# Four-batch attention with ternary feed-forward: residual added to the score diagonal, five banks in the opening, causal mask on GpSimd after the split

## The edit

The residual Q is no longer added as a tensor of its own. x is only centred and split (`x_hi`, `x_lo`); the row factor `rstd` of the key tile goes into the scores when they are copied and split, and VectorE adds `gain` = sqrt(var + eps) + 1 times the identity to the diagonal block in PSUM, so that the attention product holds both residuals but for the mean. ScalarE copies `ps_att` plus the mean to `z`, and VectorE makes both halves of `u` from it. The causal mask moves behind the split, to GpSimd, which multiplies the diagonal blocks of `a_hi` and `a_lo` in SBUF. The scale of the normalised row is no longer applied before quantising; GpSimd computes a floor for the row maximum in its place. The opening items take five banks, three of them built up chunk by chunk; the loads come in another order; the weights are prepared during the first batch; GpSimd splits all later context units instead of two in eight. The order of work is written out for all four batches, with no hardware loop.

```diff
-ITEMS = ([(j, P * j, HALF) for j in range(HT - 1)] + [(HT - 1, HALF - P, HALF + P)]
-         + [(j, HALF, L) for j in range(HT - 1)] + [(HT - 1, HALF + P, L)] + [(j, P * j, L) for j in range(HT, NT)])
+POOL_CONSTS = 7
...
+ITEMS = [(0, 0, HALF), (1, P, HALF), (2, 2 * P, HALF), (0, HALF, L), (3, 3 * P, HALF + P),
+         (1, HALF, L), (2, HALF, L), (3, HALF + P, L), (4, HALF, L), (5, HALF + P, L), (6, HALF + 2 * P, L), (7, HALF + 3 * P, L)]
 NI = len(ITEMS)
...
@@ -220,11 +216,15 @@
             half, c = divmod(n, NC)
             return c, slice(HALF * half, HALF * half + HALF)
-        def item_parts(k):
+        first_banks = [*ps_item, ps_ut, ps_had, ps_ffn]
+        def item_parts(b, k):
             _, first, end = ITEMS[k]
             cols = slice(item_base(k), item_base(k + 1))
-            return ps_item[k % 2][:, 0:end - first], a_hi[:, cols], a_lo[:, cols]
+            at_start = isinstance(b, int) and b == 0 and k < EARLY
+            ps = first_banks[k] if at_start else ps_item[k % 2]
+            return ps[:, 0:end - first], a_hi[:, cols], a_lo[:, cols]
...
                         for n in range(NC * s, NC * s + NC):
                             load_kt(b + 1, n)
                     if not last and s < NT:
...
+                    sp.wait_ge(y_done, NT * b + NT)
+                store_y(b, NT - 1)
             for n in range(NC):
                 load_kt(0, n)
-            sp.dma_start(ident[:], ident_in).then_inc(const_in, 16)
-            sp.dma_start(had[:], had_in).then_inc(const_in, 16)
-            sp.dma_start(mask[:], mask_in).then_inc(const_in, 16)
             load_x(0, 0)
-            for k in range(2):
-                load_w(k)
             for n in range(NC, NU):
                 load_kt(0, n)
-            for k in range(2, NC):
+            sp.dma_start(mask[:], mask_in).then_inc(mask_in_sem, 16)
+            sp.dma_start(ident[:], ident_in).then_inc(ident_in_sem, 16)
+            for j in range(1, 5):
+                load_x(0, j)
+            sp.dma_start(had[:], had_in).then_inc(had_in_sem, 16)
+            for k in range(NC):
                 load_w(k)
-            load_x(0, 1)
-            for j in range(2, NT):
+            for j in range(5, NT):
                 load_x(0, j)
-            with sp.Fori(0, B - 1) as b:
...
+            for b in range(B):
+                batch(b, b == B - 1)
...
+            def first_items():
+                for c in range(NC):
+                    pe.wait_ge(kt_hi_done, c + 1)
+                    for k in range(3):
+                        j, first, end = ITEMS[k]
+                        nc.tensor.matmul(item_parts(0, k)[0], kt_hi[:, c, P * j:P * j + P], kt_hi[:, c, first:end],
+                                         start=(c == 0), stop=False)
+                    pe.wait_ge(kt_lo_done[0], c + 1)
+                    for k in range(3):
+                        j, first, end = ITEMS[k]
+                        nc.tensor.matmul(item_parts(0, k)[0], kt_hi[:, c, P * j:P * j + P], kt_lo[:, c, first:end],
+                                         start=False, stop=False)
+                        last = nc.tensor.matmul(item_parts(0, k)[0], kt_lo[:, c, P * j:P * j + P], kt_hi[:, c, first:end],
+                                                start=False, stop=(c == NC - 1))
+                        if c == NC - 1:
+                            last.then_inc(item_done, 1)
...
-                for n in range(*steps):
...
             def batch(b, last):
-                for s in range(SLOTS):
-                    total = 3 * (s + 1)
-                    cuts = (total - sum(CUTS), total - CUTS[1], total) if 2 <= s < NT else (total, total, total)
-                    if s == 0:
-                        attention(b, s, (0, total))
-                    front(b, FRONT_A[s], last)
-                    if 0 < s < NT:
-                        attention(b, s, (0, cuts[0]))
-                    if 1 <= s <= NT:
-                        transpose_u(b, s - 1)
-                    if s == NT and last:
-                        hadamard(b, s - 1)
-                    if 2 <= s < NT:
-                        attention(b, s, (cuts[0], cuts[1]))
-                    if s >= 2:
-                        transpose_q(b, s - 2)
-                    if 2 <= s < NT:
-                        attention(b, s, (cuts[1], cuts[2]))
-                    front(b, FRONT_B[s], last)
-                    if 1 <= s < NT or (s == NT and not last):
-                        hadamard(b, s - 1)
-                    if s >= 2:
-                        ffn(b, s - 2)
-            for k in range(4):
-                item(0, k)
-            for k in range(4, EARLY):
...
+                item(b, 7)
+                attention(b, 1, 0, 6)
+                if first:
+                    pe.wait_ge(ident_in_sem, 16)
+                transpose_u(b, 0)
+                item(b, 8)
+                if first:
+                    pe.wait_ge(had_r_done, 4)
+                hadamard(b, 0)
+                transpose_u(b, 1)
+                item(b, 9)
+                attention(b, 2, 0, 3)
+                transpose_q(b, 0)
+                attention(b, 2, 3, 9)
+                if first:
+                    weight_row()
+                hadamard(b, 1)
+                if first:
+                    weight_transposes()
+                else:
+                    ffn(b, 0)
+                for i in range(3, 5):
+                    transpose_u(b, i - 1)
+                    item(b, i + 7)
+                    if first and i == 3:
+                        pe.wait_ge(wt_copied, 2)
+                        ffn(b, 0)
+                    attention(b, i, 0, i + 1)
+                    transpose_q(b, i - 2)
+                    attention(b, i, i + 1, 3 * i + 3)
+                    hadamard(b, i - 1)
+                    ffn(b, i - 2)
+                for i in range(5, NT):
+                    attention(b, i, 0, 2)
+                    transpose_u(b, i - 1)
+                    attention(b, i, 2, 2 + i)
+                    transpose_q(b, i - 2)
+                    attention(b, i, 2 + i, 3 * i + 3)
+                    hadamard(b, i - 1)
+                    ffn(b, i - 2)
...
                 if has_diagonal(k):
-                    act.wait_ge(masked, diagonals_before(b, k) + 1)
+                    act.wait_ge(diag_done, diagonals_before(b, k) + 1)
                 else:
                     act.wait_ge(item_done, NI * b + k + 1)
-                nc.scalar.copy(hi, ps).then_inc(item_hi, 1)
...
+            def centre_hi(b, i):
+                act.wait_ge(neg_mean_done, NT * b + i + 1)
+                nc.scalar.activation(x_hi[:, i, :], x_raw[:, i, :], ACT.Identity,
+                                     bias=neg_mean[:, i:i + 1]).then_inc(x_hi_done, 1)
+            def keep_z(b, i):
+                act.wait_ge(att_done, NT * b + i + 1)
+                if not (isinstance(b, int) and b == 0 and i < 4):
+                    act.wait_ge(y_done, NT * b + i - 3)
+                nc.scalar.activation(z[:, i % 4, :], ps_att[i % 2][:], ACT.Identity, bias=mv[:, i, 0:1]).then_inc(z_done, 1)
...
+                    split_u(b, 0)
+                    keep_z(b, 1)
+                    centre_hi(b, 3)
+                    weight_sum(2)
+                    item(b, 8)
+                    weight_sum(3)
+                else:
+                    keep_z(b, 0)
+                    centre_hi(b, 2)
+                    square(b, 0)
+                    item(b, 5)
+                    item(b, 6)
+                    centre_hi(b, 3)
+                    item(b, 7)
+                    keep_z(b, 1)
+                    split_u(b, 0)
+                    item(b, 8)
+                centre_hi(b, 4)
+                split_u(b, 1)
+                quantise(b, 0)
...
@@ -531,56 +639,46 @@
                 nc.vector.tensor_tensor(kt_lo[:, c, rows], kt_raw[:, c, rows], f32(kt_hi[:, c, rows]),
                                         ALU.subtract).then_inc(kt_lo_done[n // NC], 1)
-            def mask_item(b, k):
-                if has_diagonal(k):
-                    ps = item_parts(k)[0]
-                    dve.wait_ge(item_done, NI * b + k + 1)
-                    nc.vector.tensor_tensor(ps[:, 0:P], ps[:, 0:P], mask[:], ALU.mult).then_inc(masked, 1)
+            def add_diagonal(b, k):
+                ps = item_parts(b, k)[0]
+                j = ITEMS[k][0]
+                dve.wait_ge(item_done, NI * b + k + 1)
+                dve.wait_ge(gain_done, NT * b + j + 1)
+                nc.vector.scalar_tensor_tensor(out=ps[:, 0:P], in0=ident[:], scalar=gain[:, j:j + 1], in1=ps[:, 0:P],
+                                               op0=ALU.mult, op1=ALU.add).then_inc(diag_done, 1)
             def split_item(b, k):
-                ps, hi, lo = item_parts(k)
+                ps, hi, lo = item_parts(b, k)
+                j = ITEMS[k][0]
                 dve.wait_ge(item_hi, NI * b + k + 1)
```

(206 more changed lines are left out.)

543 lines of the change are left out of this document (250 added, 293 removed).

## What the kernel has to compute

```python
B, L, D = 4, 1024, 512
def _layernorm(x): return (x - mean(x)) / sqrt(var(x) + 1e-5)      # over the last axis
def _L0_xattn_ref(Q, K):                                            # Q = _layernorm(x), K = ctx_1024
    scores = jnp.einsum('btd,bsd->bts', K, K) * tril(ones)
    return Q + jnp.einsum('bts,bsd->btd', scores, Q)
def _L0_ffn_ref(x, weight):                                         # weight is 512 x 512
    xh = x @ H                                                      # H: Hadamard matrix / sqrt(512)
    scale = clip(max(abs(xh), axis=-1), 1e-5) / 7
    xq = clip(round(xh / scale), -8, 7) * scale
    wscale = clip(mean(abs(weight), axis=1), 1e-5)
    wq = where(weight/wscale > 0.5, 1, where(weight/wscale < -0.5, -1, 0)) * wscale
    return xq @ wq.T
x = x + _L0_xattn_ref(_layernorm(x), ctx_1024)
x = x + _L0_ffn_ref(_layernorm(x), L0_ffn_weight)
```

## Baseline

| What | Value |
|---|---|
| median time | 324.95 us (324.05 to 325.74) |
| the profiled execution: its own time / its span | 326.62 us / 324.8 us |
| TensorE (PE) matmuls | 300.1 us busy, 92% of the span |
| VectorE (DVE) | 258.8 us, 80% |
| ScalarE (ACT) | 130.8 us, 40% |
| GpSimd (POOL) | 208.9 us, 64% |
| PE busy in 0 to 25 us / in 310 to 325 us | 17.04 us / 6.78 us |
| PE busy in 100 to 120, 180 to 200, 240 to 260 us | 18.29, 18.22, 18.13 us of 20 |
| mean of one: DVE `q_full`, `z`, `z_mean`, `u` | 996, 684, 524, 732 ns |
| mean of one: POOL `q_lo`, `x_raw` sum, `u`, `kt_lo` | 1334, 1320, 793, 1558 ns |
| mean of one: DVE `ps_item` mask, `kt_lo` | 293, 704 ns |
| PE waits longest for | ACT `kt_hi` 5.7 us, DVE `a_lo` 5.4 us, ACT `v` 2.4 us, DVE `w_tern` 2.1 us |
| mean granted clock of TensorE | 0.983 of full speed |

### Profiler output for the unedited kernel

The page is one execution under the profiler, slowest core; times in us unless marked ns, Lnnn a source line. Parts: engine busy times, 40 slices in busy tenths (PEclk is TensorE's granted clock), DMA queues, the critical chain, the costliest instruction groups (busy, mean ns, idle before and its releaser), DMA issues.

```text
span 324.8 us, 5347 instructions
## 1 busy us (share of the span) xinstructions
PE 300.1 (92%) x1656; PEld 241.5 (74%) x1672; DVE 258.8 (80%) x609; ACT 130.8 (40%) x260; POOL 208.9 (64%) x271
## 2 busy tenths in 40 slices
PE   2979999999999799999999799999999799999972
PEld 1868878777897688767797688867788688877751
DVE  3998679998877679998877679999886758877764
ACT  4734454444432354445342354444343234333220
POOL 0435557789655857778763956778863836778631
PEclk9998999999999999999999999999999989999989
DMA  6943212212201811122210731112220000000012
GB/s 223 396 181 114 83 27 72 67 65 68 65 34 65 282 41 37 68 81 71 83 48 32 228 127 32 65 65 65 65 97 32 32 0 2 33 34 32 32 38 94
DMA packets 14845, 26.58 MB, mean 82 GB/s; under 512 B 1648, under 2 KB 2032, under 8 KB 14832
## 3 DMA queue, kind: packets, MB, share of 16 engines
q1 hardware_dynamic: 14832, 26.42, 23.9%
HBM read 18.02 MB, written 8.39 MB: 81 GB/s over the span
## 4 chain that ended last, share of the span: by engine, by line
PE 51%; DVE 25%; issue 15%; ACT 4%; POOL 2%; DMA 2%; SPq 0%; DVEq 0%; ACTq 0%; POOLq 0%
PE ps_item L316 20%; PE ps_att L330 15%; PE ps_ffn L363 4%; DVE u L581 3%; PE ps_had L348 3%; DVE y L616 3%; PE ps_had L349 3%; PE ps_ut L339 3%; DVE z L569 3%; DVE h_max L593 2%; DVE z_mean L575 2%; ACT ut_hi L453 2%; DVE ut_lo L587 2%; DMA kt_raw<-ctx_dram 2%; PE ps_qt L356 1%
## 5 line engine op out<-in xcount | busy, mean ns | idle before, releaser
L330 PE MATMUL ps_att<-q_hi,a_hi 128*128 128x512 f32 x144 | 62.6, 434 | 0.0
L330 PE MATMUL ps_att<-q_lo,a_hi 128*128 128x512 f32 x144 | 59.3, 412 | 0.0
L316 PE MATMUL ps_item<-kt_hi 128*128 128x512 f32 (+3 forms) x192 | 48.4, 373 | 11.1 <-ACT kt_hi L432 5.7
L798 POOL TENSOR_TENSOR y<-y,z 128x512 f32<-128x512 f32 x31 | 40.0, 1291 | 28.1 <-DVE y L616 28.1
L330 PE MATMUL ps_att<-q_hi,a_lo 128*128 128x512 f32 x144 | 56.9, 395 | 0.0
L444 ACT CAST q_hi<-q_full 128x512 fp32r<-128x512 f32 x32 | 19.9, 621 | 84.1 <-DVE q_full L562 84.1
L544 DVE TENSOR_TENSOR a_lo<-ps_item,a_hi 128x512 fp32r<-128x512 f32 (+3 forms) x48 | 26.4, 554 | 26.5 <-ACT a_hi L440 26.5
L316 PEld LDWEIGHTS ps_item<-kt_hi 128*128 128x128 f32 x192 | 33.1, 195 | 18.5 <-ACT kt_hi L432 7.1
L769 POOL TENSOR_TENSOR q_lo<-q_full,q_hi 128x512 fp32r<-128x512 f32 x32 | 42.7, 1334 | 5.2 <-ACT q_hi L444 5.2
L316 PE MATMUL ps_item<-kt_hi,kt_lo 128*128 128x512 f32 (+3 forms) x192 | 43.2, 348 | 0.0
L316 PE MATMUL ps_item<-kt_lo,kt_hi 128*128 128x512 f32 (+3 forms) x192 | 43.0, 346 | 0.0
(11 more groups left out here) (73 smaller groups left out, 578.0 us busy)
## 6 DMA issues: line engine op xcount, KB each, us to landing
kt_raw<-ctx_dram SPq DMA_DIRECT2D x32, 256.0 KB, 5.1
x_raw<-x_dram SPq DMA_DIRECT2D x32, 256.0 KB, 2.8
out_dram<-y SPq DMA_DIRECT2D x32, 256.0 KB, 2.0
w_raw<-weight_dram SPq DMA_DIRECT2D x4, 256.0 KB, 5.3
ident<-ident_dram SPq DMA_DIRECT2D x1, 64.0 KB, 3.4
had<-had_dram SPq DMA_DIRECT2D x1, 64.0 KB, 3.5
mask<-mask_dram SPq DMA_DIRECT2D x1, 64.0 KB, 4.3
```

Of the source, the lines that this page charges most:

```text
L316: last = nc.tensor.matmul(ps[:, 0:n], l[:, c, P * j:P * j + P], r[:, c, first:end], start=(n_step == 0), stop=(n_step == len(steps) - 1))
L330: last = nc.tensor.matmul(ps_att[i % 2][:], l[:, at:at + P], r[:, j, :], start=(n == 0), stop=(n == 3 * i + 2))
L798: nc.gpsimd.tensor_tensor(y[:, i % 4, :], y[:, i % 4, :], z[:, i % 4, :], ALU.add).then_inc(y_done, 1)
```

## Measured

Faster: a run takes 5.1% less time than it did.

The kernel takes 308.61 us (median, 308.38 to 308.79) against 325.35 us before: a ratio of 0.9485, 95% interval 0.9446 to 0.9525, or 16.7 us less. The forecast was 315.5 us with a range from 309.5; the way was right and the size too small.

The account below looks back on a forecast made before the run. The prediction took TensorE to set the time, busy for 300.1 of 324.8 us, so only its idle or slow time could come back. Sum: 325 - 5 - 3.5 - 1 = 315.5 us, range 309.5 to 321.

Parts of the forecast that it names:

- the middle: Between first and last stretches: nearly half of 8.5 us idle or slow TensorE time back, VectorE and GpSimd less full: minus 3.5 us.
- The opening: Before the first attention product: start near 18.5 us instead of 26.13 us, about 2.5 us returning later: minus 5 us.
- the weight work: Weight preparation moved from the start into the first batch, where it takes back about 2.5 of the 7.6 us.
- The tail: Last 15 us: `z`, `z_mean`, `u` from 2.05 to about 1.5 us, one small step before quantising gone: minus 1 us.
- The named way to a slower time: Diagonal block's longer engine chain and ScalarE's `ps_att` copy late by 0.5 us at 32 tiles: costs 16 us, giving 331 us.

## Afterwards

### Why the prediction was too small

**The step that failed is the middle, which was mis-sized: 3.5 us said, about 12 us measured.** The forecast took all idle time of TensorE in the middle, some 8.5 us, as the most that could be had, laid most of it near the three batch boundaries, and expected nearly half of it back from emptier VectorE and GpSimd and from the loop. If the 4.68 us by which the changed kernel's first batch is longer than a middle one are counted with the opening, the middle gave 1.79 + 2.88 + 2.87 + 4.74 = 12.3 us, some 1.65 us of it clock in the last batch. The forecast also read 73.5 us from batch to batch, where the middle ones take 74.95 us; nothing in its sum hangs on that. Three things were missed.

1. The largest single cause of the measured outcome: at the start of each later batch TensorE waited 1.7 to 1.8 us for the split of one score item (it had to free a PSUM bank), because VectorE did the normalisation and `u` of another tile first. With that split alone moved ahead in the old kernel, nothing else changed, the kernel took 318.26 us against 324.62 us, 6.4 us of the 16.7. In its trace that is 1.6 us in each middle batch; the rest fits clock, but was not separated. The forecast saw this idle time, 1.7 to 1.9 us near each boundary, and took it for load; order alone removes it, with the old load in place. The changed kernel has no wait at this point either.
2. Idle time is not the ceiling. In the old kernel the stages from tile 5 to 6 and from 6 to 7 took 7.78 and 8.06 us where the changed one takes 6.71 and 7.40 us with the same products, 1.73 us less, and only 0.77 us of it was listed as idle: a matmul is listed with some 0.4 us where it adds 0.23 us, which covers short gaps. VectorE paced these tiles at least in part. With its normalisation step 0.23 us a tile shorter and nothing else changed, the two stages lost 0.75 us, a batch 1.34 us, and the kernel took 319.26 us against 324.62 us.
3. VectorE's steps were priced by their means, as if they were work. Nearly half of the normalisation's 996 ns is waiting: at its shortest it took 520 ns, and on 64 columns in place of 512 it took 300 ns at its shortest but 765 ns in the mean, the long ones ending with a GpSimd step that ran beside them. The change drops that step, the 524 ns step for the mean on two columns (210 ns at its shortest) and the 732 ns `u` read from SBUF alone; `u` with one input in PSUM takes a steady 482 ns. How much of the gain this is was not tried apart.

These causes overlap and are not to be added. What the residual on the diagonal gives by itself is shown only in part: with it undone in the changed kernel a middle batch took 74.22 us in place of 72.07 us, as TensorE waited up to 1.0 us for `u`, now made from SBUF alone; the whole kernel took 322.81 us, but most of the loss came from the first batch, where the replacement step delayed the weights on GpSimd. Which of the changes (no normalisation on VectorE, later context splits on GpSimd, the new order of steps) frees tiles 5 to 7 was not tried one by one, so that part of the cause stays open; with the residual off the diagonal, and with the mask on VectorE, they stayed at 6.7 and 7.4 us.

**The opening: 5 us said, 3.5 us measured.** The first attention product came at 17.62 us, forecast 18.5 us. But the weight work, put at 2.5 us, made the first batch 4.68 us longer than a middle one, mainly between tiles 2 and 3 (10.03 us against 6.06 us). There TensorE has 24 more products, waited 1.04 us for ScalarE's scaled identities, whose scales GpSimd gave behind its thresholds of 1.70 us each, and began the weight transposes at 40.38 us, when the last ternary weights had just come from VectorE behind the last threshold. The five banks, with three items built up chunk by chunk in them, are the larger part of the opening's gain: with two banks and the items one after another the changed kernel took 313.15 us against 308.61 us.

**The tail: 1 us said, 2.2 us measured, about 1.3 us of it by the change.** Shorter steps between the last attention product and the last store were forecast, and that held: the last transposes started 2.19 us behind the start of `z`, now 1.62 us behind it. With its batches written out, the old kernel had a tail of 14.70 us in place of 15.66 us, at an undisturbed clock over the last Hadamard products; against it the change gives 1.28 us. The other 1.0 us is clock: in the old kernel the last Hadamard products followed each other after 0.21 us, in the changed one after 0.11 us (timelines of PE, before and after):

```profile
314.27 0.41 PE L348 MATMUL ps_item<-had_r,ut_hi 128*128 128x256 f32 x1
...
314.49 0.41 PE L349 MATMUL ps_item<-had_r,ut_lo 128*128 128x256 f32 x1
```

```profile
298.03 0.28 PE L361 MATMUL ps_item<-had_r,ut_lo 128*128 128x256 f32 x1
...
298.14 0.28 PE L360 MATMUL ps_item<-had_r,ut_hi 128*128 128x256 f32 x1
```

**The named way to a slower time hardly came.** It feared that the diagonal block would pass VectorE, ScalarE, VectorE and GpSimd before attention, and that ScalarE's copy of `ps_att` would delay each Hadamard step: 0.5 us at each of 32 tiles. What shows of it is one wait of 0.65 us a batch, where TensorE needs the bank of such a block (161.30 us in the second batch). The GpSimd step comes after the bank is free, and TensorE is nowhere listed as waiting for it. With the mask back on VectorE, ahead of ScalarE's copy, the kernel took 313.72 us, 5.1 us more, and that wait grew to 0.91 us.

**No part of the gain is the loop's.** With all batches written out and nothing else changed the old kernel took 324.34 us, the same as before.

### What to carry to other kernels

When a matmul engine waits for a bank, look at what its releaser did just before: a step for another tile that stands ahead in that engine's fixed order can be worth a good part of what a rewrite gains (6.4 of 16.7 us here), and moving one line tests it. Keep the row from product to freed bank as short as possible, and put work that only a later reader needs (here the mask) behind it, on another engine. Don't take listed idle time as the most that can be had: measure from tile to tile, count the products in each stretch before reading a gain from it, and compare a step's shortest with its mean to see how much of it is waiting.

### What the runs showed of the hardware

VectorE waits out whole GpSimd instructions. The normalisation on 64 columns took 0.30 us at its shortest, 1.33 us from 142.32 us, when a GpSimd sum ran from 142.31 us for 1.30 us, and 0.81 us where the GpSimd step beside it was a shorter one of 0.74 us. Another, from 96.98 to 98.16 us, ended just behind a GpSimd sum that ran from 96.82 to 98.11 us. `u` from two SBUF inputs took 0.47 to 1.49 us in the old kernel, and in the changed one, with one input in PSUM, 482 ns in the mean and never over 0.49 us. The Trainium skill, "SBUF — State Buffer", section "Who interferes with whom", says that a VectorE instruction in a two-port mode, or one with two SBUF inputs against a GpSimd reader, contends with GpSimd, that the one to issue first keeps the shared port pair for its whole length, and that one with at most one SBUF input outside those modes doesn't contend. These traces agree: on two SBUF inputs by the 1.49 us, on the one that issues first by the pair at 96.82 and 96.98 us, on a single SBUF input by the 482 ns. No trace names the mode in which the normalisation ran.

Idle time of TensorE sometimes cost clock as well. After the 1.80 us wait of the old kernel's last batch the granted clock fell (columns: stretch, its length, busy us and count of PE, PEld, DVE, ACT, POOL, then the granted clock and DMA):

```profile
260.00:265.00 5.00, 5.00 (x20) 4.15 (x19) 2.33 (x5) 1.07 (x2) 2.80 (x3) 0.73 0.00 0
```

Products that follow each other after 0.23 us at 2.4 GHz did so after 0.43 us there, which is the 1.2 GHz level. In the last batch the stages from tile 0 to 1 and from 1 to 2 took 11.09 and 8.60 us against 10.43 and 7.61 us in the second, so the clock accounts for some 1.65 us of the last batch's 4.74 us. The same wait in the second and third batch, and in the last one of the written-out kernel, was not followed by such a fall, so it can't be counted on in either direction; it is also one reason why the spans differ by 18.0 us and the medians by 16.7 us: the old kernel's profiled execution took 326.62 us, more than its other runs.
